# Second attention layer: score banks in PSUM split two and four instead of three and three

## The edit

Of the six PSUM banks of scores the K scores get two (0 and 1) and the Q scores four (2 to 5), in place of three and three. The waits follow: a K matmul waits for the exponential two before it rather than three, a Q matmul for the maximum four before it rather than three. The scratch tile of the masked maxima gets four slots. Number, order and shapes of the instructions stay.

```diff
-            junk = sbuf(phd, "junk", [P, 3, 512], BF)
+            junk = sbuf(phd, "junk", [P, 4, 512], BF)
...
-        KM, QM, X1, Y1 = 0, 3, 6, 7
+        KM, QM, X1, Y1 = 0, 2, 6, 7
+        NKM, NQM = 2, 4
...
-                    pe.wait_ge(s["qm_max"], ONE + E0 + max(n - 2, 0))
+                    pe.wait_ge(s["qm_max"], ONE + E0 + max(n - NQM + 1, 0))
                     rows = slice(HS * h, HS * h + HS)
-                    pe.matmul(psum[:, QM + n % 3, 0:w], qTa[rows, p, i * P:(i + 1) * P], kT1[rows, g % 3, k0:k0 + w],
+                    pe.matmul(psum[:, QM + n % NQM, 0:w], qTa[rows, p, i * P:(i + 1) * P], kT1[rows, g % 3, k0:k0 + w],
                               start=True, stop=True).then_inc(s["qm_psum"], 1)
...
-                    pe.wait_ge(s["km_exp"], ONE + E0 + max(n - 2, 0))
+                    pe.wait_ge(s["km_exp"], ONE + E0 + max(n - NKM + 1, 0))
                     rows = slice(HS * (j % 2), HS * (j % 2) + HS)
-                    pe.matmul(psum[:, KM + n % 3, 0:w], kT1[rows, g % 3, i * P:(i + 1) * P],
+                    pe.matmul(psum[:, KM + n % NKM, 0:w], kT1[rows, g % 3, i * P:(i + 1) * P],
                               qTb[rows, 2 * (g % 2) + j // 2, q0:q0 + w], start=True, stop=True).then_inc(s["km_psum"], 1)
...
-                    act.activation(p1[:, c % 3, j, 0:w], psum[:, KM + n % 3, 0:w], ACT.Exp).then_inc(s["km_exp"], 1)
+                    act.activation(p1[:, c % 3, j, 0:w], psum[:, KM + n % NKM, 0:w], ACT.Exp).then_inc(s["km_exp"], 1)
...
-                    src, dst = psum[:, QM + n % 3, 0:w], nm1[:, p, h, k0 // 512, i:i + 1]
+                    src, dst = psum[:, QM + n % NQM, 0:w], nm1[:, p, h, k0 // 512, i:i + 1]
                     if k0 + w == (i + 1) * P:
-                        last = dve.tensor_tensor_reduce(junk[:, n % 3, 0:w], src, mask_q[:, 512 - w:512], 1.0, -3.0e38,
+                        last = dve.tensor_tensor_reduce(junk[:, n % NQM, 0:w], src, mask_q[:, 512 - w:512], 1.0, -3.0e38,
                                                         ALU.add, ALU.max, dst)
```

## The program it belongs to

```
x = x + L0_attn(layernorm(x)) * silu(L0_ffn(layernorm(x)))
xn = layernorm(x)
# L1 attention: 32 query heads, 8 key/value heads, head size 16
q, k, v = rope(xn @ Wq), rope(xn @ Wk), xn @ Wv
scores = q k^T / sqrt(16), causal mask
s = softmax(scores) @ v @ Wo
x = x + s * silu(L1_ffn(xn))
```

## The kernel as it stood

| | |
|---|---|
| time, median of 3 runs | 4131.43 us (4129.7 to 4141.04) |
| the profiled execution's own time | 4146.1 us |
| its span | 4144.4 us |
| mean granted clock of TensorE | 0.932 |
| TensorE busy (PE) | 3837.9 us, 93% |
| VectorE busy (DVE) | 2588.2 us, 62% |
| ScalarE busy (ACT) | 1903.4 us, 46% |
| GpSimd busy (POOL) | 1169.8 us, 28% |
| K scores (L896) | x768, 283.5 us |
| Q scores (L887) | x768, 279.4 us |
| exponentials (L1177) | x768, 324.6 us |

### Its profile

The page is one execution under the profiler, slowest core; times in us unless marked ns, Lnnn a source line. Parts: engine busy times, 40 slices in busy tenths (PEclk is TensorE's granted clock), DMA queues, the critical chain, the costliest instruction groups (busy, mean ns, idle before and its releaser), DMA issues.

```text
span 4144.4 us, 67445 instructions
## 1 busy us (share of the span) xinstructions
PE 3837.9 (93%) x24080; PEld 3025.2 (73%) x24080; DVE 2588.2 (62%) x5305; ACT 1903.4 (46%) x3756; POOL 1169.8 (28%) x1018
## 2 busy tenths in 40 slices
PE   5899999999999997888879999999999999978888
PEld 4688888888888886544357888888888888864443
DVE  5565665656565666677365665657565666667783
ACT  1444454545445452266414454545444454523563
POOL 2323242323323222221113242323323242232120
PEclk8899999999999998788679999999999999987796
DMA  4111010101101110000021010101101010100000
GB/s 139 49 29 32 22 39 22 34 24 29 37 27 32 29 59 29 12 13 15 13 76 57 22 39 22 34 24 29 37 27 32 22 42 21 57 28 14 15 14 31
DMA packets 62898, 137.97 MB, mean 33 GB/s; under 512 B 10402, under 2 KB 11172, under 8 KB 61988
## 3 DMA queue, kind: packets, MB, share of 16 engines
q1 hardware_dynamic: 60132, 127.64, 10.8%
q10 hardware_dynamic: 2368, 5.24, 0.4%
HBM read 73.08 MB, written 9.44 MB: 20 GB/s over the span
## 4 chain that ended last, share of the span: by engine, by line
PE 81%; DVE 8%; issue 4%; ACT 3%; POOL 1%; DMA 1%; DVEq 1%; POOLq 0%; SPq 0%; ACTq 0%
PE psum L231 20%; PE psum L232 19%; PE psum L233 19%; PE psum L747 10%; PE psum L911 4%; PE psum L896 3%; PE psum L887 2%; DVE junk L1544 2%; PE psum L877 2%; PE psum L730 2%; DVE nm L1547 1%; ACT p L1177 1%; DVE sumT L1566 1%; DVE pT_lo L1396 1%; PE psum L969 1%
## 5 line engine op out<-in xcount | busy, mean ns | idle before, releaser
L1396 DVE TENSOR_TENSOR pT_lo<-psum,pT_hi 128x512 fp32r<-128x512 f32 x1024 | 678.8, 684 | 340.6 <-ACT pT_hi L1083 340.6
L1075 ACT ACTIVATE probs<-psum,stat 128x896 f32<-128x896 f32 x512 | 517.8, 1011 | 686.0 <-DVE stat L1380 681.4
L1083 ACT ACTIVATE pT_hi<-psum 128x512 fp32r<-128x512 f32 x1024 | 552.7, 593 | 238.8 <-PE psum L747 238.7
L1380 DVE TENSOR_REDUCE stat<-psum 128x1 f32<-128x896 f32 x512 | 554.1, 1082 | 106.6 <-PE psum L730 55.3
L231 PE MATMUL psum<-pT_hi,v_lo 128*128 128x256 f32 (+1 forms) x2048 | 595.7, 291 | 4.2 <-DVE pT_lo L1396 4.2
L232 PE MATMUL psum<-pT_lo,v_hi 128*128 128x256 f32 (+1 forms) x2048 | 575.4, 281 | 0.0
L233 PE MATMUL psum<-pT_hi,v_hi 128*128 128x256 f32 (+1 forms) x2048 | 574.9, 281 | 0.0
L747 PE MATMUL psum<-ident,probs 128*128 128x128 f32 x3584 | 520.6, 274 | 16.1 <-DVE pT_lo L1396 15.0
L231 PE MATMUL psum<-kT_hi,qT_lo 128*128 128x512 f32 (+1 forms) x1024 | 453.2, 443 | 43.2 <-issue 26.7
L747 PEld LDWEIGHTS psum<-ident,probs 128*128 128x128 f32 x3584 | 417.1, 140 | 48.7 <-DVE pT_lo L1396 17.7
L1177 ACT ACTIVATE p<-psum 128x512 f32<-128x512 f32 (+3 forms) x768 | 324.6, 501 | 228.6 <-PE psum L896 225.2
(11 more groups left out here) (242 smaller groups left out, 8178.5 us busy)
## 6 DMA issues: line engine op xcount, KB each, us to landing
swp<-raw SPq DMA_DIRECT2D x160, 256.0 KB, 3.5
w_st<-in_wq SPq DMA_DIRECT2D x64, 256.0 KB, 3.5
w_st<-in_wo SPq DMA_DIRECT2D x64, 256.0 KB, 3.3
pr_x<-in_x SPq DMA_DIRECT2D x1, 4096.0 KB, 14.6
xn<-in_x ACTq DMA_DIRECT2D x2, 2048.0 KB, 9.5
w_st<-in_wk SPq DMA_DIRECT2D x16, 256.0 KB, 3.5
w_st<-in_wv SPq DMA_DIRECT2D x16, 256.0 KB, 2.6
g_scratch<-xn SPq DMA_DIRECT2D x2, 2048.0 KB, 7.7
```

The source lines that it names most:

```text
L1075: act.activation(probs[:, t % 3, :], psum[:, 2 * (t % 2):2 * (t % 2) + 2, :] .rearrange("p a n -> p (a n)")[:, 0:KEYS], ACT.Exp, bias=stat ...
L1083: act.activation(pT_hi[:, (t // 2) % 2, 4 * k:4 * k + 4, (t % 2) * P:(t % 2 + 1) * P], psum[:, TA + k, :].rearrange("p (k n) -> p k n", k= ...
L1380: dve.tensor_reduce(stat[:, 0, t % 4:t % 4 + 1], psum[:, 2 * (t % 2):2 * (t % 2) + 2, :] .rearrange("p a n -> p (a n)")[:, 0:KEYS], AX.X, ...
L1396: dve.tensor_tensor(pT_lo[dst], psum[:, TA + k, :].rearrange("p (k n) -> p k n", k=4), pT_hi[dst].bitcast(F), ALU.subtract).then_inc(s["t_ ...
```

## Expected

TensorE, working in program order, was taken to pace the second layer's attention. About 45 us lost to waits for exponentials, about 12 us back from the fourth Q bank and 12 us for clock gave 4176 us, between 4150 and 4225.

## On the chip

The edit cost 0.67% of the run time.

With two banks for K and four for Q the kernel takes 4160.81 us (4156.59 to 4162.59) against 4130.95 us (4129.7 to 4141.04) in the same call: ratio 1.0067, interval 1.0046 to 1.0088, so 19 to 36 us slower, 28 in the middle. The profiled executions differ by 10 us only (spans 4144.4 and 4154.8), because the one of before was 15 us slower than its median and the one of the change 4 us faster.

A forecast was written before the change was run, and what follows sets the result against it.

The forecast's parts named there:

- The main step of the forecast: Second layer's attention, long chunks: fourth K comes one exponential later, 3.9 us per group, 62 us over sixteen groups.
- its hiding at the lower clock: In roughly a fifth of the time, K and Q pairs outlast the exponentials, hiding most of the delay; leaves about 45 us.
- the return of the fourth Q bank: Fourth Q's wait for a maximum removed, at the reciprocals and in the opening maxima: about 12 us back.
- the cost in clock: A TensorE that pauses more may be granted the lower clock more often: 12 us added.
- Short chunks: Steps with short chunks lose little from two K banks, since the fourth Q waits for a maximum there.
- The opening: Opening maxima: the fourth Q bank pays there too, within the about 12 us back; no separate size given.
- The reciprocals: Twelve stretches where VectorE's reciprocals hold up the maxima: the fourth Q bank gives 1 us each.
- The rival: Deeper Q queue keeps the clock up through the reciprocals, worth more than the exponentials' waits: 4125 us; not-slower chances 0.05 and 0.06.

## Looking back

### Why the prediction was right, and where it was not

The forecast was 4176 us, between 4150 and 4225, slower with a chance of 0.89. The kernel takes 4160.8 us against 4131. Direction and range hold; the loss was 28 us (19 to 36) where 45 were forecast. The main step of the forecast is what happened. The price of that step, its hiding at the lower clock, the return of the fourth Q bank and the cost in clock were each mis-sized, with errors that partly cancel, so that the total came within the range is in part luck.

A group below is the work of one key/value head, twelve steps on TensorE; a step computes K scores of one chunk, w = 512, 384, 256 or 128 wide, and beside them Q scores. There are eight groups (0 to 7) in each of two passes.

**The main cause: with two banks the third K matmul of a step waits for the first exponential and the fourth for the second.** This was the forecast's main step, and it is shown. Before, the matmul that started 1.18 us into a 512-wide step was the fourth K; after, it is the third, the fourth follows at 1.67 us, and all behind it in TensorE's order shifts. The K part alone (two banks for K, still three for Q) takes 4193.5 us, ratio 1.013 to before (1.0111 to 1.015), about 54 us. Giving Q the fourth bank takes 26 us (by the ratios) to 33 us (by the medians) of that back. In a group that runs wholly at full clock the three kernels take 34.90, 37.96 and 36.53 us. A rule of the Trainium skill bears on it (Perfetto Trace Analysis, Optimization Strategy): a gap that repeats for a stretch on the engine that should be saturated can mean too few buffers in SBUF or PSUM. The trace agrees: waits of K's weight loads for an exponential went from 99 to 153 times in 250 us.

**Its size was put too high, and the lower clock does not hide it.** The forecast was 3.9 us a group, six chunks of 512 at 0.51 and two of 384 at 0.41. Measured in the full-clock group: 2.41 + 0.52 = 2.9 us. The delay is less than one exponential on average because the step is not always paced by it alone: after the output copy on ScalarE, before the fifth step, the fourth K already waited 0.7 us, and that step lost 0.2 us. The forecast then took 62 us down to 45, on the ground that at the lower clock, put at a fifth of the time, the K and Q pairs outlast the exponentials and hide most of the delay. Both halves of that failed. The lower clock holds for 36% of the loops (mean 0.82), where the fifth was read from one stretch of 100 us. And the delay is as large there: two 512-wide steps that take 3.89 and 3.47 us at the lower clock with three K banks take 4.39 and 3.96 with two, 0.50 and 0.49 us more. The last group, which has no Q scores and lies wholly at the lower clock, lost 3.7 us, in short chunks too. The price per group that was too high and the hiding that did not happen nearly cancelled, so it is luck that 45 us came near the 54 us of the K bank alone.

**The failed step: what the fourth Q bank gives back was put at 12 us, and it is 26 to 33.** Three parts of it were mis-sized. (They are read from traces. The 26 to 33 us are from timed executions; the traces of the kernels with two and three and with two and four banks lie 50 us apart, as the first is of an execution 13 us above its median and the second of one 4 us below.)
- Short chunks were said to lose little and gain nothing. The forecast saw that the fourth Q waits for a maximum there (0.27 us in a 128-wide step of the kernel before), and did not draw the conclusion: with that wait gone, the four steps of 256 and 128 become 1.30 us shorter per full-clock group, against 0.11 us longer with two and three banks. Over some twelve groups that makes 17 us, an estimate from the full-clock price, and it is the largest part missed.
- The opening, where almost only Q scores run, takes 45.5 us in each pass before, 47.1 with two and three banks and 41.9 with two and four: the fourth Q bank gives back 5.2 us a pass, 10 us in all.
- The reciprocals were said to give 1 us each, twelve of them. In groups 2 and 4 they give nothing that lasts: the bank carries TensorE past the fourth Q into the next wait, 4.99 us for VectorE's copy of transposed queries, which stands behind the same reciprocals and maxima. The six steps from the first reciprocal on take 26.4 to 28.0 us in the four such groups, 25.6 to 26.7 before and 27.2 to 27.7 with two and three banks. In group 6, where no copy and no further maxima follow, the pauses vanish: the two steps at the reciprocals take 8.0 and 8.7 us in the two passes, not 13.2, and the group 84.8 us over both passes, not 89.8, though without reciprocals it is slower with two and four banks (31.25 to 34.35 us in the first pass). With all the reciprocals left out the distance of the two kernels is 46 us (4077.5 and 4123.3), so they do take part of the loss away, at one place. How much of that is the clock is open: without them the second pass of group 6 runs at 1.00 with three and three banks and at 0.74 with two and four.

**The clock.** The forecast added 12 us for more time at 1.2 GHz. At a mean granted clock of 0.82 before, and 0.82 and 0.81 after, 223 of 620 us and 241 of 650 us of the loops are at the lower level, and 7 of these 18 us are only the longer last group. By the mean clock of each group, groups 0 to 5 have 24 us more at the lower level and group 6 has 12 less. A 512-wide step of the changed kernel takes 2.92 us at full clock and 3.95 at the lower, 0.26 us lost for each us spent there, so by this estimate the net is some 3 us, not 12. Groups 0 to 5 lose 28.0 us in the traces, where 12 times 1.63 us, the full-clock price, would be 19.6; the same estimate gives 6 of the other 8 us. More than half of the 8 lies in one place, the first group of the first pass (38.41 us at 0.86 before, 44.90 at 0.68 after; 39.30 at 0.90 in the second pass); why the clock fell there was not isolated. With two and three banks TensorE pauses at both places, and in the traced execution 339 of 692 us are at 1.2 GHz; by its median that kernel is 14 us slower than the 4179 us expected from full-clock prices. The Trainium skill (TensorE: Matmul & The Clock Gate, A second HAM failure mode: psum-queue depth-cycling) describes a bf16 kernel whose cycling through PSUM banks makes TensorE idle briefly between groups of matmuls, so that its clock goes up and down and throughput falls. The trace of the kernel with two and three banks agrees, with a mean clock of 0.76 and 0.75 in the loops against 0.82.

**The rival did not happen.** It was that the deeper Q queue keeps the clock up through the reciprocals and outweighs the rest, 4125 us. In groups 2 and 4, after the 4.99 us pause, the K matmuls take 0.79 us, as they do in the kernel before after its pauses (0.50 at full clock). In group 6 the clock did rise, from 0.66 to 0.71 in the first pass, and that is inside the 5 us that the group gained over both passes.

The sum in the traces, both passes: opening -7.3, groups 0 to 5 +28.0, group 6 -5.0, last group +7.4, together +23 of the 25 us between the spans (4129.7 and 4154.8).

### What to carry to other kernels

When buffers move from one consumer to another, price both sides in every kind of step: the loss shows where the first consumer's instruction is long, the gain where it is short, and a forecast that counts one side alone is wrong by the other. A wait seen in the profile for the buffer being added is a gain to be counted, even if it is 0.3 us, when it recurs in each step. Before a delay is written off as hidden at the lower clock, compare a step that lies at that clock in both kernels: here it cost 0.5 us at either level. And a deeper queue helps past a stall of the consumer only if nothing else that the same engine must deliver comes right behind it; look for the next wait on that engine before counting the stall as saved.

### What was not expected of the hardware

The same kernel's timed executions spread over 4121.4 to 4141.5 us, and two profiles of it, with spans of 4144.4 and 4129.7 us, differ in the second layer's loops by 13.4 us (316.6 and 309.9 us a pass), although steps at full clock have the same durations in both to 0.02 us. What differs is the time at the lower clock, some 45 us more in the slower one (mean 0.79 against 0.82 in the loops). A single pair of profiles would have put the cost of the change at 10 us; a comparison of groups that run wholly at full clock (34.90 and 36.53 us) gives the sign, and the price of one group, without that noise.
